# A two-batch transformer pair: the first attention's opening reordered, side work moved into the top-k search

## The diff under test

The first batch goes alone through normalisation, transposition, queries, sample and sampled keys, up to its first score step; the second batch's queries and sampled keys are made around the first steps. Of the constants only the identity is loaded early, behind the first batch's x; the second batch's x comes right after it. The keys and values of the first attention move into the score steps (`a_key_columns`, `a_value_rows`), the value bias is added by TensorE. The cross attentions' keys and values (`pre_groups`, `pre_copies`) and the exponentials of the decay tables move from the score steps behind them, into the time of the search. On GpSimd the table's mask and the value blocks move to later places.

```diff
-        KEYS_AT, PRE_AT, QROWS_AT = (1, 9, 17), (2, 6, 10, 14, 18, 22), (26, 29)
+        KEYS_AT, PRE_BANK, QROWS_AT = (3, 11, 19), (3, 4, 5), (26, 29)
+        COLUMNS_AT, ROWS_AT = (7, 9), (15, 17)
...
-            for b in range(B):
-                sp.dma_start(x_tm[:, b * CB:(b + 1) * CB, :], x_v[:, b * CB:(b + 1) * CB, :]).then_inc(s(f"x_in{b}"), 16)
-                if b == 0:
-                    sp.dma_start(cst[:, :], consts).then_inc(s("in_first"), 16)
-                    sp.dma_start(sidx_i, sidx).then_inc(s("in_first"), 16)
-                    sp.dma_start(sm[:, :], small).then_inc(s("in_first"), 16)
+            sp.dma_start(x_tm[:, 0:CB, :], x_v[:, 0:CB, :]).then_inc(s("x_in0"), 16)
+            sp.dma_start(cst[:, 0:P], consts[:, 0:P]).then_inc(s("in_id"), 16)
+            sp.dma_start(x_tm[:, CB:NT, :], x_v[:, CB:NT, :]).then_inc(s("x_in1"), 16)
+            sp.dma_start(sm[:, :], small).then_inc(s("in_first"), 16)
+            sp.dma_start(sidx_i, sidx).then_inc(s("in_first"), 16)
             sp.dma_start(wa_sb[:, :], wa).then_inc(s("in_attn"), 16)
             sp.dma_start(colsb[:, :], cols).then_inc(s("in_attn"), 16)
-            sp.dma_start(rowsb[:, :], rows).then_inc(s("in_attn"), 16)
+            sp.dma_start(cst[:, P:], consts[:, P:]).then_inc(s("in_cst"), 16)
+            sp.dma_start(rowsb[:, :], rows).then_inc(s("in_rows"), 16)
             sp.dma_start(ctxT[:, :, :], ctxt).then_inc(s("in_ctx"), 16)
             sp.dma_start(wb_sb[:, :], wb).then_inc(s("in_ctx"), 16)
...
-            keep_warm(24, 0)
-            pe.wait_ge(s("in_first"), 16 * 3)
-            ln_transpose(0)
-            pe.wait_ge(s("ohs"), 1)
-            for b in range(B):
+            keep_warm(15, 0)
+            pe.wait_ge(s("in_id"), 16)
+            turn_batch(0, 0, 6)
+            keep_warm(3, 1)
+            pe.wait_ge(s("in_attn"), 16 * 2)
+
+            def a_queries(b):
+
+                pe.wait_ge(s("xnT"), b + 1)
+                mm(ps[:, 4 + b, :], w("a_q"), xnT[:, b, 1:S + 1], start=True, stop=True).then_inc(s("a_q_ps"), 1)
+
+            def a_sample(b):
+
                 for c in range(CB):
                     i = mm(ps[:, b, 0:NS], xn_tm[:, CB * b + c, :], ohs[:, c, :], start=(c == 0), stop=(c == CB - 1))
                 i.then_inc(s("xsamp_ps"), 1)
-            pe.wait_ge(s("in_attn"), 16 * 3)
-            for b in range(B):
+
+            def a_sample_keys(b):
+
                 pe.wait_ge(s("xsamp"), b + 1)
                 mm(ps[:, 2 + b, 0:NS], w("a_k"), xsamp[:, b, :], start=True, stop=True).then_inc(s("ks_ps"), 1)
-            for b in range(B):
-                pe.wait_ge(s("xnT"), b + 1)
-                mm(ps[:, 4 + b, :], w("a_q"), xnT[:, b, 1:S + 1], start=True, stop=True).then_inc(s("a_q_ps"), 1)
-            for b in range(B):
-                mm(ps[:, b, :], w("a_k"), xnT[:, b, 1:S + 1], start=True, stop=True).then_inc(s("a_k_ps"), 1)
-            for b in range(B):
-                pe.wait_ge(s("ks"), b + 1)
-                for j in range(CB):
-                    i = mm(ps[:, 2 + b, j * P:(j + 1) * P], xnchunk(CB * b + j), w("a_v"), start=True, stop=True)
-                i.then_inc(s("a_v_ps"), 1)
+
+            a_queries(0)
+            pe.wait_ge(s("ohs"), 1)
+            a_sample(0)
+            turn_batch(0, 1, 5)
+            keep_warm(2, 3)
+            a_sample_keys(0)
+            a_sample(1)
+            keep_warm(3, 3)
 
...
-                    if i:
-                        pe.wait_ge(s("pre"), i)
+                    bank = PRE_BANK[i % 3]
+                    if i >= 3:
+                        pe.wait_ge(s("pre"), i - 2)
...
-                    yield
-
-            pre = pre_groups()
 
...
+            def a_key_columns(b):
+
+                pe.wait_ge(s("a_bd"), 4) if b == 0 else pe.wait_ge(s("a_k"), 1)
+                mm(ps[:, 7, :], w("a_k"), xnT[:, b, 1:S + 1], start=True, stop=True).then_inc(s("a_k_ps"), 1)
+
+            def a_value_rows(b):
+
+                pe.wait_ge(s("a_bd"), 6) if b == 0 else pe.wait_ge(s("a_v"), 1)
+                for j in range(CB):
+                    o = ps[:, 7, j * P:(j + 1) * P]
+                    mm(o, xnchunk(CB * b + j), w("a_v"), start=True, stop=False)
+                    i = mm(o, ones[0:1, :], row("a_bv")[0:1, :], start=False, stop=True)
+                i.then_inc(s("a_v_ps"), 1)
+
             pe.wait_ge(s("sel"), 1)
-            pe.wait_ge(s("ksl"), B)
             a_keys(0)
-            pe.wait_ge(s("a_ql"), B)
             a_pack(0)
-            pe.wait_ge(s("a_q"), 2)
-            pe.wait_ge(s("in_ctx"), 16 * 9)
-            groups = 0
+            a_queries(1)
+            a_sample_keys(1)
...
-                pair = 4 - 2 * (n % 3)
+                pair = 2 * (n % 3)
                 if j == 0:
                     pe.wait_ge(s("a_bd"), m + 1)
                     pe.wait_ge(s("a_qp"), m + 1)
+                if n == 0:
+                    pe.wait_ge(s("xsamp"), 2)
                 if n == 1:
-                    pe.wait_ge(s("a_v"), 2)
+                    pe.wait_ge(s("ks"), 2)
                 if n == 2:
-                    pe.wait_ge(s("a_k"), 2)
+                    pe.wait_ge(s("a_q"), 2)
...
-                    if groups:
-                        pe.wait_ge(s("pre"), groups)
                     a_pack(m + 1)
                 elif n in KEYS_AT:
+                    if n == KEYS_AT[1]:
+                        pe.wait_ge(s("a_k"), 2)
+                    if n == KEYS_AT[2]:
+                        pe.wait_ge(s("a_v"), 2)
                     a_keys(1 + KEYS_AT.index(n))
-                elif n in PRE_AT:
-                    pe.wait_ge(s("a_qp"), m + 2)
-                    next(pre)
-                    groups += 1
+                elif n in COLUMNS_AT:
+                    a_key_columns(COLUMNS_AT.index(n))
+                elif n in ROWS_AT:
+                    if n == ROWS_AT[0]:
+                        pe.wait_ge(s("in_cst"), 16)
+                        pe.wait_ge(s("in_rows"), 16)
+                    a_value_rows(ROWS_AT.index(n))
                 elif n in QROWS_AT:
                     b = QROWS_AT.index(n)
                     if b == 0:
                         pe.wait_ge(s("a_qp"), B * G)
-                        pe.wait_ge(s("pre"), 6)
...
-            keep_warm(7, 5)
-
+            pre_groups()
+            keep_warm(5, 7)
+
+            pe.wait_ge(s("ones_r"), 1)
             for b in range(B):
                 pe.wait_ge(s("diag"), b + 1)
                 mm(ps[:, b, :], ones_r[:, :], diag[b], start=True, stop=True).then_inc(s("ib_ps"), 1)
-            keep_warm(6, 5)
+            keep_warm(6, 7)
             pe.wait_ge(s("vm"), B)
+            pe.wait_ge(s("pre"), 6)
...
+            act.wait_ge(s("filled"), 2)
+            copy_batch(0, 0, 6)
+            act.wait_ge(s("in_attn"), 16 * 2)
+            query_copy_first(0)
+            sample_copy(0)
+            query_high(0)
+            sample_keys(0)
+            sample_keys_high(0)
+            copy_batch(0, 1, 5)
+            sample_copy(1)
+            act.wait_ge(s("in_first"), 16 * 2)
...
+            key_blocks(0, (0,))
             query_rows(0)
-            for b in range(B):
-                act.wait_ge(s("a_k_ps"), b + 1)
-                A(KT[:, b, :], ps[:, b, :], ACT.Identity, bias=col("a_bk")).then_inc(s("a_k"), 1)
+            sample_keys(1)
+            query_copy_first(1)
+            key_blocks(0, (1,))
+            sample_keys_high(1)
+            query_high(1)
...
-                    yield
-
-            pre = pre_copies()
+
             for n in range(B * G * CB):
                 m = n // CB
                 if n % 4 == 0 and m + 1 < B * G:
                     query_rows(m + 1)
                 elif n in KEYS_AT:
                     key_blocks(1 + KEYS_AT.index(n))
-                elif n in PRE_AT:
-                    next(pre)
+                elif n in COLUMNS_AT:
+                    key_columns(COLUMNS_AT.index(n))
+                elif n in ROWS_AT:
+                    value_rows(ROWS_AT.index(n))
...
-                if n == 13:
-
-                    act.wait_ge(s("lam_ok"), 4)
-                    A(rpow[:, :], trow, ACT.Exp, scale=lamc[:, 1:2]).then_inc(s("tabs"), 1)
-                    A(kpow[:, :], lamr[:, :], ACT.Exp, scale=ncol).then_inc(s("tabs"), 1)
-                    A(w128, lamc[:, 1:2], ACT.Exp, scale=float(P)).then_inc(s("tabs"), 1)
-                if n == 21:
-
-                    act.wait_ge(s("gap"), 1)
-                    A(Wtab[:, :, :], Wtab[:, :, :], ACT.Exp, scale=-1.0).then_inc(s("wexp"), 1)
 
             act.wait_ge(s("mT_ps"), 1)
             A(MT[:, 0, :], ps[0:32, 6, :], ACT.Copy).then_inc(s("mT"), 1)
+            pre_copies()
+            act.wait_ge(s("vm_ps"), B)
+            A(Vmb[:, :, :].rearrange("p b d -> p (b d)"), ps[:, 2, 0:2 * P], ACT.Copy).then_inc(s("vm"), 1)
+            A(Vmc[:, :], ps[:, 2, 256:256 + B], ACT.Copy).then_inc(s("vm"), 1)
```

(143 more changed lines are left out.)

## The program it belongs to

```python
K_sample = K[:, :, sample_idx, :]                              # 256 sampled keys
scores_sample = einsum('bhsd,bhud->bhsu', Q, K_sample) / scale
M = scores_sample.max(axis=-1) - scores_sample.mean(axis=-1)
_, top_idx = top_k(M, u)                                       # 31 queries of each head
Q_reduce = take_along_axis(Q, top_idx[..., None], axis=2)
attn_probs = softmax(einsum('bhud,bhsd->bhus', Q_reduce, K) / scale)
context = einsum('bhus,bhsd->bhud', attn_probs, V)
out = broadcast_to(V.mean(axis=2), ...).at[b, h, top_idx].set(context)
```

## Baseline

| | us |
|---|---|
| median of 3 runs (385.76 to 388.11) | 386.16 |
| the profiled execution's own time | 387.42 |
| its span in the trace | 385.6 |
| first `Mx` reduction starts | 29.43 |
| the last score step's reduction ends, about | 70.8 |
| first round of the search starts | 72.88 |
| first softmax exponential of this attention starts | 91.15 |

### One profiled run, no edit

The page is one execution under the profiler, slowest core; times in us unless marked ns, Lnnn a source line. Parts: engine busy times, 40 slices in busy tenths (PEclk is TensorE's granted clock), DMA queues, the critical chain, the costliest instruction groups (busy, mean ns, idle before and its releaser), DMA issues.

```text
span 385.6 us, 5615 instructions
## 1 busy us (share of the span) xinstructions
PE 346.6 (90%) x2112; PEld 203.8 (53%) x2112; DVE 267.1 (69%) x693; ACT 144.6 (37%) x285; POOL 62.8 (16%) x72
## 2 busy tenths in 40 slices
PE   7866886998999999999999989999999999998890
PEld 2645554845664353445458755555535334546690
DVE  3347999797766454877975566887885178867865
ACT  0476771303532456045420234113216520348450
POOL 3400939000013000110000110000130001422401
PEclk9898999659999999999999999999999999799996
DMA  7700000000000000000000030000000000000000
GB/s 266 256 3 0 3 0 2 0 0 0 2 3 27 0 2 3 0 0 0 3 0 2 0 110 2 2 3 2 0 2 0 2 1 2 0 0 3 0 29 27
DMA packets 5070, 7.25 MB, mean 19 GB/s; under 512 B 1331, under 2 KB 3891, under 8 KB 4915
## 3 DMA queue, kind: packets, MB, share of 16 engines
q1 hardware_dynamic: 5043, 6.89, 5.4%
HBM read 6.36 MB, written 0.52 MB: 18 GB/s over the span
## 4 chain that ended last, share of the span: by engine, by line
PE 62%; DVE 24%; issue 6%; ACT 4%; POOL 1%; DMA 1%; POOLq 0%; DVEq 0%; ACTq 0%
DVE Mx L1381 8%; PE ps L582 4%; PE ps L735 4%; PE ps L737 4%; PE ps L760 3%; PE ps L563 3%; PE ps L950 3%; PE ps L828 3%; PE ps L595 3%; PE ps L325 2%; PE ps L599 2%; PE ps L852 2%; DVE st L1326 2%; PE ps L499 2%; DVE mxp L1467 2%
## 5 line engine op out<-in xcount | busy, mean ns | idle before, releaser
L1863 POOL TENSOR_TENSOR rstd<-veps,half 128x4 f32<-128x4 f32 x14 | 14.2, 1014 | 235.3 <-DVE veps L1331 220.9
L325 PE MATMUL ps<-half 128*128 128x512 bf16 x172 | 48.5, 415 | 1.1 <-POOL xnT L1897 1.1
L1381 DVE TENSOR_REDUCE Mx<-ps 128x4 f32<-128x1024 f32 x32 | 36.7, 1213 | 7.6 <-PE ps L430 7.6
L1467 DVE TENSOR_REDUCE mxp<-ps 128x8 f32<-128x616 f32 x32 | 24.6, 796 | 13.5 <-PE ps L563 13.5
L325 PEld LDWEIGHTS ps<-half 128*128 128x128 bf16 x172 | 18.3, 112 | 25.3 <-issue 13.5
L1039 ACT ACTIVATE xnT<-ps 128x512 f32<-128x512 f32 x10 | 6.0, 598 | 60.7 <-PE ps L331 60.7
L430 PE MATMUL ps<-bd,Qp 128*128 128x512 f32 x64 | 22.9, 457 | 6.4 <-ACT Qp L1079 3.3
L563 PE MATMUL ps<-Kbd,Qh_f 32*128 32x308 f32 x128 | 22.1, 456 | 0.8 <-DVE mxp L1467 0.6
L582 PE MATMUL ps<-Qh_f,Kbd 32*103 32x512 f32 x96 | 22.3, 624 | 0.3
L1685 DVE TENSOR_TENSOR big<-ps,Wtab 128x512 f32<-128x512 f32 x32 | 19.8, 680 | 1.2 <-PE ps L828 1.2
L1188 ACT ACTIVATE aux<-ps 103x512 f32<-103x512 f32 x32 | 16.8, 599 | 9.1 <-PE ps L583 9.1
(11 more groups left out here) (335 smaller groups left out, 724.5 us busy)
## 6 DMA issues: line engine op xcount, KB each, us to landing
wm_sb<-wm_dram SPq DMA_DIRECT2D x1, 1728.0 KB, 7.7
wm_sb<-w_dram SPq DMA_DIRECT2D x2, 512.0 KB, 4.1
cst<-consts_dram SPq DMA_DIRECT2D x1, 640.0 KB, 3.9
x_tm<-x_dram SPq DMA_DIRECT2D x2, 256.0 KB, 4.0
rowsb<-rows_dram SPq DMA_DIRECT2D x1, 512.0 KB, 5.7
wb_sb<-wb_dram SPq DMA_DIRECT2D x1, 512.0 KB
out_dram<-aux SPq DMA_DIRECT2D x2, 256.0 KB, 2.3
wr_sb<-wr_dram SPq DMA_DIRECT2D x1, 320.0 KB, 6.8
```

The source lines that it names most:

```text
L325: mm(ps[:, bank, 0:cols], const16[:, 0:P], const16[:, 0:cols], start=True, stop=True)
L1381: V.tensor_reduce(Mx[:, j, b, 4 * g:4 * g + 4], ps[:, pair:pair + 2, :].rearrange("p v (h n) -> p (v h) n", n=NS), AXX, ALU.max).then_inc( ...
L1467: V.tensor_reduce(mxp[:, b, j, 64 * u:64 * u + 64:HD].rearrange("p (v h) -> p v h", v=2), ps[:, bank:bank + 2, 0:4 * NC].rearrange("p v (h ...
```

## Measured

Change in run time: +1.9%.

The changed kernel takes 394.65 us (median of 4 runs, 393.75 to 395.68) against 386.88 us before: ratio 1.0186, 95% interval 1.0147 to 1.0226. It is slower by 7.8 us. Medians here are over all runs of a kernel; a ratio is not the quotient of two medians and leaves out runs that took over 1.5% longer than the same kernel's fastest, so the two can differ.

A forecast was written before the change was run, and what follows sets the result against it. The path to the search was taken to run through the start, then 32 VectorE reductions of 1.21 us; VectorE sets the search's pace. 7.3 + 0.8 - 1.7 - 0.4 = 6.0 us off 386.2 gives 380.2 us, range 376.8 to 383.8.

The forecast's parts named there:

- The start: Path up to the first score step: VectorE's first reduction at 22.1 us instead of 29.43, 7.3 us earlier.
- The 32 score steps: VectorE's wait of 1.83 us and a shorter one go, about 1.5 us of second-batch work comes in: gain 0.8 us.
- The late broadcast of the indices: In the search, TensorE's six groups wait for ScalarE's copies and five fillers follow: broadcast about 1.7 us too late.
- GpSimd's table work beside the attention: Table work on GpSimd beside the attention costs perhaps 0.4 us more.
- The way to the other side that was named: Cross groups hold the search's broadcast 5 us longer than put down, the early start gains only 3 us: 389.5 us.

## Review

### Why the prediction was wrong

It forecast 380.2 us (376.8 to 383.8) with a chance of 0.05 for slower by over 1%; the change cost 1.9%, 394.65 against 386.88 us. The start came even earlier than forecast, and the losses behind it took more than that back.

The main cause, and the one that the forecast had as a term and got wrong, is the place that the change gave to a GpSimd multiplication of 128 x 2048 elements, the mask of the decay tables. It now runs when the attention's softmax begins. VectorE's one-hot row there, a 128 x 512 instruction from SBUF to SBUF, takes 3.63 us instead of 0.48; the second exponential comes 2.3 us later relative to the first, TensorE idles 2.77 us, and its granted clock falls from 1.0 (2.4 GHz) to 0.5 (1.2 GHz) until about 114 us, and from that exponential to the next layer norm it takes 8.3 us longer. With that multiplication alone moved there, the kernel before took 395.23 us against 387.16, which is as much as the whole change cost. With all the GpSimd work taken out of that place, the changed kernel took 388.64 us in the median of ten runs instead of 394.65, and the four fastest of them 381.4 to 387.1. On the blocking, the Trainium skill, "SBUF — State Buffer", section "Who interferes with whom", says that VectorE in a two-port mode and GpSimd exclude each other for a whole instruction; the trace agrees, as VectorE's instruction ended 0.30 us after GpSimd's. It also agrees for a GpSimd fill, which only writes: with the multiplication alone moved away, another of these one-hot rows, started beside a short GpSimd addition and 0.33 us ahead of a fill of 3.51 us, took 4.12 us and ended 0.28 us after the fill.

Point by point:

- **The start.** The forecast had VectorE's first reduction of scores at 22.1 us, 7.3 us earlier. It came at 20.44, 9.0 us earlier. The mechanism was right: normalisation at 6.85 (forecast 6.7), and half of the block copies; but the path through them was shorter than put down.
- **The 32 score steps, a gain of 0.8 us forecast.** They lost 3.5 us. The old wait of 1.83 us and a shorter one went, and about 1.5 us of the second batch's work came in between, as forecast; but waits of 1.23 and 2.67 us came too, behind the value rows (the attention's values, which TensorE now makes between the steps). Their bias, added by VectorE before, is now a one-row product behind each 128-row one. The forecast named neither. A batch's rows take 3.2 us with these products and 1.06 without. With them left out, and nothing else, the kernel took 385.97 us, 8.7 less. This is the second cause, and in the medians of the changed kernel it is no smaller than the first (8.7 against 6.0 us), though part of it is the work of adding the bias, which a complete kernel must do somewhere. Leaving these products out and moving GpSimd's work away gave 15.1 us together (379.52).
- **Between the steps and the search** a further 1.7 us went: the products of the means took 3.43 us instead of 1.92, at a granted clock of 0.50. The forecast had no term for it.
- **The late broadcast of the indices, 1.7 us forecast.** Right in kind and too small: VectorE waited 2.89 us for it, behind the cross attentions' keys and values (the six groups) and five fillers.
- **GpSimd's table work beside the attention, 0.4 us forecast.** This is the step that failed most. It was taken as a small slowing of VectorE. It was a full block of one instruction on the critical chain, and the term behind it, TensorE's clock after its idle time, was missing: 2.3 + 8.3 = 10.6 us in the trace.
- **The way to the other side that was named** (the same six groups hold the broadcast 5 us longer than put down) is not what happened: it was 1.2 us longer.

Why an idle time of 2.77 us costs 8.3 more: with 13 filler products in that gap (their results are not used), TensorE's clock stayed at 1.00 though VectorE was blocked just as long, and the next layer norm began at 112.80 us instead of 120.84, about 7 us of it behind the blocked instruction. The Trainium skill, "TensorE: Matmul & The Clock Gate", section "What's actually happening", says that the clock follows how busy TensorE has been; those two traces agree. In the median the filler gave 4.6 us (390.06). The 1.3 us that are left of the 8.3 are not accounted for in full; in the filler's trace a later one-hot row took 2.33 us beside the fill.

Open is what in some runs lowers the clock elsewhere: with GpSimd's work moved away, ten runs of one kernel went from 381.4 to 391.4 us, with mean granted clocks from 0.981 down to 0.939.

### What to carry to other kernels

Before side work on GpSimd is moved, list what VectorE does in the new place. In the kernel before, beside reductions from PSUM, the 4.5 us multiplication left each of them at about 1.21 us; beside one SBUF-to-SBUF row on the critical chain it cost the same kernel 8.1 us (395.23 against 387.16), about as much as the reordering brings with both losses undone (7.7, without the work of adding the bias). Price a new wait not by its length alone but by whether TensorE goes idle in it, and if it does, compare the time behind it at both levels of the clock. Work taken off VectorE is not free on TensorE: a bias as a one-row product tripled the time of the products that it was added to.

### What the runs showed of the hardware

- One-row products are not small ones. At a granted clock of 1.00, four pairs of a 128-row and a one-row product, 128 columns each, took 3.2 us, about 0.41 us for each product; four 128-row ones alone took 1.06 us, 0.27 each. Why both kinds are slow in alternation was not tried.
- The clock fell where the record shows no idle time. In the changed kernel TensorE is shown as busy all the time from 37 to 49 us, and yet the clock goes down at 45. Its stretches of 2 us (columns: stretch, us, PE, PEld, DVE, ACT, POOL busy, clock, DMA share, GB/s):

```profile
43.00:45.00 2.00, 2.00 (x11) 1.40 (x11) 0.75 (x1) 0.00 (x0) 0.00 (x0) 1.00 0.00 0
45.00:47.00 2.00, 2.00 (x7) 1.51 (x7) 0.58 (x1) 0.60 (x1) 0.00 (x0) 0.65 0.01 4
47.00:49.00 2.00, 2.00 (x8) 1.77 (x7) 1.80 (x3) 0.87 (x3) 0.00 (x0) 0.50 0.00 0
```

  It fell right behind the one-row products. In the two traces without them it stayed at 1.00 there, and in three of the four with them it fell somewhere between 40 and 49 us; but in the fourth (all of GpSimd's work moved) it stayed at 1.00 too, so the link is not shown.
- How long a low clock lasts differs between traces: about 18 us in the changed kernel, under 9 us in the kernel before with the mask late, behind the same block of 3.63 us.
